# Cross-attention and two FFN layers on one core: a second pair of key and value buffers, and an earlier refill, in both attention stages

**Trace summary.** The page is one execution under the profiler, slowest core; times in us unless marked ns, Lnnn a source line. Parts: engine busy times, 40 slices in busy tenths (PEclk is TensorE's granted clock), DMA queues, the critical chain, the costliest instruction groups (busy, mean ns, idle before and its releaser), DMA issues. The chain is left out here.

```text
span 1208.6 us, 19899 instructions
## 1 busy us (share of the span) xinstructions
PE 1031.1 (85%) x6860; PEld 943.5 (78%) x6860; DVE 821.1 (68%) x2033; ACT 498.2 (41%) x1028; POOL 541.0 (45%) x593
## 2 busy tenths in 40 slices
PE   7887899659999999999996998998998996448682
PEld 5687899538899999999995888998898994148672
DVE  3598888775667667666645888768868774548651
ACT  3343455233434333334222544544544552227551
POOL 2166678692010010010002655655656672248986
PEclk9898999959999999999997998998998998769986
DMA  9000000040220220220200000000000004538654
GB/s 267 0 1 1 1 1 1 2 139 1 70 70 1 71 70 0 70 69 1 71 1 5 1 1 1 1 1 1 0 0 1 1 1 150 183 114 220 144 118 48
DMA packets 49437, 57.54 MB, mean 48 GB/s; under 512 B 5000, under 2 KB 45520, under 8 KB 49360
## 3 DMA queue, kind: packets, MB, share of 16 engines
q1 hardware_dynamic: 43216, 48.15, 12.6%
q0 software_dynamic: 6144, 8.39, 4.1%
HBM read 43.95 MB, written 12.58 MB: 47 GB/s over the span
## 5 line engine op out<-in xcount | busy, mean ns | idle before, releaser
L84 POOL TENSOR_TENSOR wait_carry<-one 128x1 f32<-128x1 f32 x169 | 63.1, 377 | 335.1 <-DVE f0.xn L1155 149.1
L1089 ACT ACTIVATE f0.hid<-bank,f0.b 128x512 f32<-128x512 f32 x128 | 88.3, 690 | 231.3 <-PE bank L966 229.2
L983 PE MATMUL bank<-f0.w_hi,f0.h_hi 128*128 128x256 f32 x512 | 146.3, 286 | 0.0
L983 PE MATMUL bank<-f0.w_hi,f0.h_lo 128*128 128x256 f32 x512 | 143.1, 279 | 0.0
L983 PE MATMUL bank<-f0.w_lo,f0.h_hi 128*128 128x256 f32 x512 | 142.9, 279 | 0.0
L1174 DVE CAST f0.h_hi<-f0.hid 128x512 fp32r<-128x512 f32 x128 | 55.9, 437 | 124.5 <-ACT f0.hid L1089 124.2
L726 POOL TENSOR_TENSOR a1.ex<-a1.ex,a1.rc 128x616 f32<-128x616 f32 x64 | 78.0, 1219 | 135.5 <-DVE a1.rc L630 135.4
L966 PE MATMUL bank<-f0.xT_hi,f0.w_hi 128*128 128x512 f32 x256 | 101.8, 397 | 8.5 <-DVE f0.w_lo L1168 8.5
L732 POOL TENSOR_TENSOR a1.pT_lo<-a1.pT,a1.pT_hi 128x640 fp32r<-128x640 f32 x64 | 101.4, 1584 | 3.8 <-ACT a1.pT L561 3.8
L966 PE MATMUL bank<-f0.xT_hi,f0.w_lo 128*128 128x512 f32 x256 | 102.0, 398 | 0.0
L966 PE MATMUL bank<-f0.xT_lo,f0.w_hi 128*128 128x512 f32 x256 | 101.5, 397 | 0.0
(11 more groups left out here) (252 smaller groups left out, 3187.6 us busy)
## 6 DMA issues: line engine op xcount, KB each, us to landing
stage<-f_w SPq DMA_DIRECT2D x16, 1024.0 KB, 6.2
f1.raw<-f_w SPq DMA_DIRECT2D x48, 256.0 KB, 3.4
x_res<-x_in SPq DMA_DIRECT2D x4, 1024.0 KB, 11.4
xn_rows<-f1c.xn SPq DMA_DIRECT2D x4, 1024.0 KB, 5.1
out<-x_res SPq DMA_DIRECT2D x4, 1024.0 KB, 11.1
stage<-a_wqT SPq DMA_DIRECT2D x1, 1024.0 KB, 7.0
stage<-a_wo SPq DMA_DIRECT2D x1, 1024.0 KB, 9.5
a0.w_next<-a_wk SPq DMA_DIRECT2D x1, 768.0 KB, 8.2
```

Source lines behind the costliest of these rows:

```text
L84: ins = engine.tensor_tensor(spare, self.one[:], self.one[:], ALU.mult)
L983: mm = pe.matmul(y_of(i, t), ht[:, i % RING, bass.ts(t, P)], w2_of(wt, j, f), start=(f == 0 and n == 0 and t % 2 == 0), stop=(f == FT - 1 ...
L1089: act.activation(hid[:, i % 2, :], h_bank[i % 2][:], ACT.Gelu, bias=b1[:, j, f:f + 1]).then_inc(gelu_done, 1)
```

**Old kernel.**

| what | value |
|---|---|
| time, median of 3 runs (lowest to highest) | 1214.56 us (1213.77 to 1215.27) |
| span of the profiled execution | 1208.6 us |
| TensorE (PE) busy | 1031.1 us, 85% |
| VectorE (DVE) busy | 821.1 us, 68% |
| ScalarE (ACT) busy | 498.2 us, 41% |
| GpSimd (POOL) busy | 541.0 us, 45% |

**Computes.**

```python
q = (x @ Wq).reshape(B, Nq, h, dh)
k = (context @ Wk).reshape(B, Nk, h, dh)
v = (context @ Wv).reshape(B, Nk, h, dh)
scores = jnp.einsum('bqhd,bkhd->bhqk', q, k) * scale
attn = jax.nn.softmax(scores, axis=-1)
out = jnp.einsum('bhqk,bkhd->bqhd', attn, v).reshape(B, Nq, h * dh)
return out @ Wo + bo
...
x = x + _L0_xattn_ref(_layernorm(x, axis=-1), ctx_768, ...)
x = x + _L0_ffn_ref(_layernorm(x, axis=-1), ...)
x = x + _L1_xattn_ref(_layernorm(x, axis=-1), ctx_768, ...)
x = x + _L1_ffn_ref(_layernorm(x, axis=-1), ...)
```

**Patch.** kdiag and vdiag get a second buffer, chosen by the parity of the pass. The refill for the pass after next moves from the last step of a pass (step 7) to step 4, without the wait that stood before it, and its four copies come in another order (both keys, then both values). In vdiag the zeros between the heads' blocks shrink: a head takes 128 + 154 columns in place of 640 + 154, and the start of a slice is computed to match. The matmuls, their shapes and their number stay. kdiag grows from 616 to 1232 columns, vdiag shrinks from 3176 to 2256 (both buffers).

```diff
@@ -120,6 +120,7 @@
     LAG_T, LAG_AV, LAG_RES, LAG_ST, LAG_AG, LAG_FIN = 2, 3, 4, 6, 8, 9
     STEPS = UB + LAG_FIN + 1
     ROUTER_AT = 12
+    PLACE_AT = NT // 2
 
     def place(it, k):
 
@@ -145,8 +146,8 @@
         wqT, wo = pr.query_weights(layer)
         bo = sb("bo", [P, D])
 
-        vdiag = sb("vdiag", [P, GP * (PW + 2 * NC)])
-        kdiag = sb("kdiag", [P, GP, 2, NC])
+        vdiag = sb("vdiag", [P, 2, GP * (P + 2 * NC)])
+        kdiag = sb("kdiag", [P, 2, GP, 2, NC])
         g_hi = sb("g_hi", [P, 2, KD, GW], F32R)
         g_lo = sb("g_lo", [P, 2, KD, GW], F32R)
         v_hi = sb("v_hi", [P, 2, NCH, D], F32R)
@@ -247,8 +248,8 @@
 
             return groups == 1 or k % UB >= NT
 
-        def vdiag_rows(lo, off):
-            v = vdiag[lo:lo + DH, :].rearrange("p (g z) -> p g z", g=GP)
+        def vdiag_rows(q, lo, off):
+            v = vdiag[lo:lo + DH, q % 2, :].rearrange("p (g z) -> p g z", g=GP)
             return v[:, :, off:off + NC]
 
         def pass_of(it, q):
@@ -267,14 +268,14 @@
                 for k in range(GP // 2):
                     pair = half * GP // 2 + k
                     mm = pe.matmul(bank[:, bass.ts(k, 2 * NC)], wqT[:, g * GP + pair, bass.ts(kd, P)],
-                                   kdiag[:, pair, :, :].rearrange("p o j -> p (o j)"), start=True, stop=True)
+                                   kdiag[:, q % 2, pair, :, :].rearrange("p o j -> p (o j)"), start=True, stop=True)
             else:
                 c0, m = V_USES[j - 2 * KD]
                 for c in range(c0, c0 + m):
 
                     inside = [h for h in range(GP) if h * 2 * NC < (c + 1) * P and (h + 1) * 2 * NC > c * P]
                     for h in inside:
-                        mm = pe.matmul(bank[:, bass.ts(c - c0, D)], vdiag[:, h * PW + c * P:h * PW + c * P + P],
+                        mm = pe.matmul(bank[:, bass.ts(c - c0, D)], vdiag[:, q % 2, (h + c) * P:(h + c) * P + P],
                                        wo[:, g * GP + h, :], start=(h == inside[0]), stop=(h == inside[-1]))
             return mm
 
@@ -297,15 +298,21 @@
             return dve.tensor_tensor(v_lo[:, p, c0:c0 + m, :].rearrange("p c d -> p (c d)"), bank[:, 0:m * D],
                                      v_hi[:, p, c0:c0 + m, :].bitcast(F32).rearrange("p c d -> p (c d)"), ALU.subtract)
 
-        def place_kv(dve, it, q, done):
+        def place_k(dve, it, q):
 
             b, _, g = pass_of(it, q)
-            pr.wait_apart(dve, misc_free, done + 1)
             for odd in range(2):
                 lo = DH * odd
-                dve.tensor_copy(vdiag_rows(lo, NC * odd), vT[lo:lo + DH, g * GP:(g + 1) * GP, bass.ts(b, NC)])
-                ins = dve.tensor_copy(kdiag[lo:lo + DH, :, odd, :], kT[lo:lo + DH, g * GP:(g + 1) * GP, bass.ts(b, NC)])
-            ins.then_inc(vdiag_ready, 1)
+                ins = dve.tensor_copy(kdiag[lo:lo + DH, q % 2, :, odd, :], kT[lo:lo + DH, g * GP:(g + 1) * GP, bass.ts(b, NC)])
+            return ins
+
+        def place_v(dve, it, q):
+
+            b, _, g = pass_of(it, q)
+            for odd in range(2):
+                lo = DH * odd
+                ins = dve.tensor_copy(vdiag_rows(q, lo, NC * odd), vT[lo:lo + DH, g * GP:(g + 1) * GP, bass.ts(b, NC)])
+            return ins
 
         OWN = 2 * pairs
         NEXT = HEADS[1] if load else 0
@@ -430,19 +437,14 @@
                         take_mean(dve, b)
                     dve.wait_ge(proj_copied, OWN)
                 dve.wait_ge(kdiag_zeroed, 1)
-                for odd in range(2):
-                    lo = DH * odd
-                    ins = dve.tensor_copy(kdiag[lo:lo + DH, :, odd, :], kT[lo:lo + DH, 0:GP, 0:NC])
-                ins.then_inc(kdiag_ready, 1)
+                place_k(dve, 0, 0).then_inc(kdiag_ready, 1)
                 dve.wait_ge(vdiag_zeroed, 1)
-                for odd in range(2):
-                    lo = DH * odd
-                    ins = dve.tensor_copy(vdiag_rows(lo, NC * odd), vT[lo:lo + DH, 0:GP, 0:NC])
-                ins.then_inc(vdiag_ready, 1)
+                place_v(dve, 0, 0).then_inc(vdiag_ready, 1)
                 for j in range(SETUP):
                     dve.wait_ge(misc_hi, j + 1)
                     setup_lo(dve, 0, first_bank[j], 0, j).then_inc(misc_free, 1)
-                place_kv(dve, 0, 1, SETUP)
+                place_k(dve, 0, 1)
+                place_v(dve, 0, 1).then_inc(vdiag_ready, 1)
 
             @block.gpsimd
             def _(pool):
@@ -704,8 +706,9 @@
                     if k < UB:
                         score_sub(it, k)
                         done = done + len(uses[k])
-                        if k % NT == NT - 1 and not last:
-                            place_kv(dve, it, k // NT + 2, done)
+                        if k % NT == PLACE_AT and not last:
+                            place_k(dve, it, k // NT + 2)
+                            place_v(dve, it, k // NT + 2).then_inc(vdiag_ready, 1)
                     if load and last and 0 <= k - ROUTER_AT < NT:
                         router_sum(k - ROUTER_AT)
                     if first:
```

**Effect.** Change in run time: -1.1%.

| | kernel before | kernel after | ratio, 95% interval |
|---|---|---|---|
| first comparison, median | 1214.16 us | 1196.71 us | 0.9894 [0.9855, 0.9933] |
| again, with more runs | 1210.63 us | 1192.79 us | 0.9863 [0.9831, 0.9895] |
| span of the profiled execution | 1208.6 us | 1197.7 us | |

A forecast was written before the change was run, and what follows sets the result against it. TensorE sets the pace, idling behind VectorE's refills at pass starts. Savings of 4.8 us (a1 passes without transposes) and 5 us (passes with transposes, a1 and a0) make about 9.8, rounded to 9: 1205.5 us, range 1196 to 1213 us.

The forecast's parts named there:

- Bound: Both attention stages: TensorE sets the pace and at a pass's start idles behind VectorE's 3.07 us refill.
- Second stage, passes without transposes: a1: the 2.8 us kdiag wait goes, about 1.2 us returns on xT_lo; 1.6 us saved, three times, 4.8 us.
- Second stage, passes with transposes: a1: refill still precedes an xT_lo a set-up waits on; longer set-up matmuls hide perhaps 1 us, three times.
- First stage, 1 us a refill: a0: two refills in passes with transposes save 1 us each, part of the 5 us for such passes.
- The sum of waits: Both stages: 4.8 + 5 = about 9.8 us saved, rounded down to 9 for small follow-on waits.
- The reason given: Set-up at a pass's start: freed from the newest refill, which moves to the fifth step, where set-up work still runs.
- The 3.07 us of a refill: VectorE, each refill: two key copies of 887 ns and two value copies of 648 ns; no copy taken away.

**Why the prediction was right, and which terms were off.**

The main cause of the outcome: in the passes of the second attention stage that transpose no input tiles, the refill of the key and value buffers no longer stands directly ahead of the set-up that reads it. TensorE's wait there fell from 2.8 to 0.5 us, three times. With that, the waits behind the refill in this stage fell from 18.4 to 9.7 us, and its 2367 matmuls took 4.5 us less at a higher mean clock: together 13.0 us of a stage of 367.3 us. The first attention stage gave nothing. All of the change except the new place of the refill, tried by itself, took 1213.0 us, no faster than before. Over the kernel the time fell from 1214.2 to 1196.7 us (ratio 0.9894 [0.9855, 0.9933]), and in a second comparison from 1210.6 to 1192.8 us.

- Forecast: faster, 1205.5 us, between 1196 and 1213 us. The direction held, and 1196.7 us lies just inside the range; the gain was 13 us by the ratio (17 us in the repeat) where 9 us had been said. The repeat's 1192.8 us lies below the range, though the kernel before was 3.5 us faster there too. That the total came out inside is in part luck, as the terms below show.
- Bound: TensorE sets the pace and idles behind VectorE's refill. Right: with the refills left out of the loop the kernel took 1173.9 us, 3.0% less, and both stages shrank (169.4 to 160.3 us and 367.3 to 339.4 us).
- Second stage, passes without transposes: 1.2 of 3.07 us were to come back as a wait. It came back, where it was said, on the low part of an input tile, but at 0.5 us; so 2.3 us were saved each time in place of 1.6 us.
- Second stage, passes with transposes: 1 us each was to be saved. The wait fell from 3.3 to 2.8 us, 0.6 us each: VectorE has even less to spare in the fifth step than was assumed.
- First stage, 1 us a refill: wrong. Its two waits behind a refill moved from the start of a pass (4.4 and 3.6 us) to the fifth step at nearly full length (3.4 and 3.1 us), and smaller ones stayed or came up at the start of a pass. On the low part of an input tile it was 11.0 + 2.3 us in all before (pass start + later steps) and 7.0 + 7.0 us after. The 11.0 us had been put down to the refill, but with the refills left out of the loop 7.0 + 2.4 us remain, so only about 4 us were the refill's.
- The sum of waits was thus nearly right, 9.8 us forecast and 8.7 - 0.7 = 8.0 us measured. What made the gain larger was a term that was not in the sum: the clock. TensorE fell to 1.2 GHz at or right behind seven of the eight waits of 2.7 us and more that followed a refill before, and at four of the five after. With fewer such waits the second stage's mean granted clock rose from 0.94 to 0.96 (0.97 in the repeat).
- The reason given was partly misread: the change was said to free the set-up from the newest refill. The set-up still reads that one; what changed is that the refill is half a pass old when it does. Two buffers and the narrow padding with the refill left in its old place took 1213.0 us (ratio 1.0034 [1.0014, 1.0053]), no faster than before. Padding alone: 0.9994 [0.9969, 1.0018].
- The 3.07 us of a refill (2.93 or 3.53 us, by the pass) were taken as fixed. They are mostly standing still: a copy takes 0.30 to 0.32 us when GpSimd does nothing beside it, four of them 1.3 us. Written as a maximum over one element, each copy takes 0.46 us beside the same GpSimd work, and the kernel takes 1178.3 us with the refill in the new place and 1184.5 us in the old one, with one buffer. In the old place that edit of the operation, with narrower padding, brought 27 us, more than the whole change.
- What the change left on the table was its engine: with the refill on ScalarE, the key copies in the seventh and the value copies in the eighth step, one buffer each, the kernel took 1169.8 us (ratio 0.9677 [0.9646, 0.9708]), 23 us less than the changed kernel.

**What to carry to other kernels.**

Before moving a short job on a busy engine to another place in the loop, look at how long it takes there against its shortest instance (here up to 1.7 us against 0.3 us) and at what runs beside it: making it short, or giving it to an engine with time to spare, brought 27 to 40 us here, where the move alone brought 13 to 17. A second buffer gives nothing by itself; it is a permit to refill earlier, and the gain depends on whether the engine has slack at the new place, read as idle time in that step. A wait near 3 us in a dense stream of matmuls can cost its own length and some of the clock behind it, so price removed waits above their face value.

**What the runs showed of the hardware that was not expected.**

- VectorE's copy within SBUF stands still while GpSimd works on wide operands in SBUF: 0.30 us at best, 1.09 us on average for the keys, and two key copies that started during one GpSimd operation ended 0.2 us after the end of the next. In the changed kernel every copy that began inside a GpSimd operation on 256 columns or more ended 0.2 us behind it. An operation on two operands in SBUF does the same (0.46 to 1.75 us). A maximum over one element (0.46 us) and a copy on ScalarE (0.46 us) do not. What GpSimd does matters too: beside its memset, which only writes, a copy stood still (2.05 us), while the operation on two operands took 0.47 us; and beside a GpSimd operation of 1.65 us on 8 columns three copies took 0.31 to 0.32 us each. The Trainium skill, SBUF — State Buffer, "Who interferes with whom", states this rule: copies can contend with GpSimd for a shared port pair, instructions with two SBUF inputs contend with GpSimd instructions that read SBUF but not with those that only write it, a reduction on trn2 never contends, and ScalarE has its own ports. The measurements agree with it: the copies and the two-operand form stood still (up to 1.67 and 1.75 us beside GpSimd's arithmetic), the reduction and ScalarE did not (0.46 us). The copies beside the 8-column operation stay an open case.
- Refills written so that VectorE does not stand still also keep the clock up: the mean granted clock over the first stage was 0.96 in the kernel before and 1.00 with the one-operand copies, where the longest wait after a refill was 1.7 us in the new place and 2.6 us in the old one. Which single wait near 3 us lowers the clock varies between runs with equal waits (0.96 and 0.97 in the second stage of the changed kernel), so it was not settled what decides it.
- The first fill of the second stage's buffers waits for GpSimd's memset of the key buffer, and its first copy then stands still for the next memset: TensorE waits 5.9 us there before, 5.7 us with the change, 4.2 us with narrow padding and one buffer. With two buffers it is 4.2 us as well when the fill is written as a maximum, with one operand or with two.
